# One store per combined tile instead of four, in a two-layer attention kernel

### Which function is being tuned?

```python
def _layer(x, cooccur, wq, bq, wk, bk, wv, bv, scale):
    q = x @ wq.T + bq
    k = x @ wk.T + bk
    v = x @ wv.T + bv
    att = jax.nn.softmax(jnp.einsum('ac,bc->ab', q, k) * scale, axis=-1)
    att = att + cooccur
    return jax.nn.relu(att @ v)
x1 = _layer(x, cooccur, wq0, bq0, wk0, bk0, wv0, bv0, scale) + (x @ wres.T + bres)
x2 = _layer(x1, cooccur, wq1, bq1, wk1, bk1, wv1, bv1, scale) + x1
out = _layernorm(x + x2, axis=-1)
```

### What does the change do?

The scratch gets the shape of a whole tile, and the tile is stored by one transfer, after its four chunks are combined. The four band reads follow when that store has landed; they read the same 2 KB pieces, now 8 KB apart in the scratch.

```diff
-        scratch = nc.dram_tensor("band_scratch", (SLOTS, CHUNKS, P, BANK), F32).ap()
+        scratch = nc.dram_tensor("band_scratch", (SLOTS, P, N), F32).ap()
...
-        bounced = [sem(f"bounced{i}") for i in range(CHUNKS)]
+        bounced = sem("bounced")
...
             def spread(n):
                 if n >= SLOTS:
                     sp.wait_ge(tile_turned, (n - SLOTS + 1) * GROUP)
+                sp.wait_ge(combined, (n + 1) * CHUNKS)
+                sp.dma_start(scratch[n % SLOTS], mix[:, n % SLOTS]).then_inc(bounced, DMA)
+                sp.wait_ge(bounced, DMA * (n + 1))
                 for i in range(CHUNKS):
-                    sp.wait_ge(combined, n * CHUNKS + i + 1)
-                    sp.dma_start(scratch[n % SLOTS, i], mix[:, n % SLOTS, i * BANK:(i + 1) * BANK])\
-                        .then_inc(bounced[i], DMA)
-                for i in range(CHUNKS):
-                    sp.wait_ge(bounced[i], DMA * (n + 1))
-                    sp.dma_start(band(bands, i)[:, n % SLOTS], scratch[n % SLOTS, i].rearrange("(b c) n -> c b n", b=BANDS))\
+                    part = scratch[n % SLOTS, :, i * BANK:(i + 1) * BANK]
+                    sp.dma_start(band(bands, i)[:, n % SLOTS], part.rearrange("(b c) n -> c b n", b=BANDS))\
                         .then_inc(banded[n % SLOTS], DMA)
```

### What does the profiler show before the change?

How to read it: one execution, slowest core, us unless ns; L and a number is a source line. 1 busy time by engine, 2 the same in 40 slices (tenths; PEclk the granted TensorE clock), 3 DMA queues, 4 the chain that set the end, 5 groups by cost and what they waited for, 6 DMA issues and landing times.

```text
span 503.8 us, 5890 instructions
## 1 busy us (share of the span) xinstructions
PE 458.9 (91%) x2028; PEld 372.8 (74%) x2028; DVE 349.9 (69%) x630; ACT 180.2 (36%) x278; POOL 158.8 (32%) x139
## 2 busy tenths in 40 slices
PE   6899989989999999986999989799989998797891
PEld 6788877878888888855887777688778887575681
DVE  3557887756688677786337796567788867687644
ACT  5443325335244333534413422334333433241430
POOL 2000002504343545455400000344435443455451
PEclk8899989999999999997999988899999999978797
DMA  8909999999999999995005999999999997999312
GB/s 276 210 33 269 272 249 261 253 253 244 225 268 266 261 266 246 265 269 110 0 1 157 245 262 259 262 256 261 254 268 261 259 257 210 266 264 246 105 28 56
DMA packets 51774, 109.27 MB, mean 217 GB/s; under 512 B 7836, under 2 KB 13856, under 8 KB 47648
## 3 DMA queue, kind: packets, MB, share of 16 engines
q1 hardware_dynamic: 50528, 108.29, 82.7%
q10 hardware_dynamic: 1152, 0.60, 0.5%
q0 software_dynamic: 64, 0.00, 0.0%
HBM read 73.21 MB, written 35.65 MB: 216 GB/s over the span
## 4 chain that ended last, share of the span: by engine, by line
PE 50%; DMA 23%; DVE 17%; issue 4%; SPq 3%; ACT 1%; POOLq 0%; DVEq 0%; POOL 0%
PE psum L906 20%; PE psum L926 19%; DMA band_scratch<-mix 13%; DMA bands<-band_scratch 7%; DVE mix L612 5%; PE psum L886 5%; DVE turned L632 4%; DVE chunk_max L590 3%; PE psum L859 2%; PE psum L876 2%; DMA turned<-x_columns 2%; PE psum L890 2%; DMA out<-y 1%; SPq L204 1%; ACT probs L412 1%
## 5 line engine op out<-in xcount | busy, mean ns | idle before, releaser
L287 POOL TENSOR_TENSOR ring<-turned,ring 128x512 fp32r<-128x512 f32 x112 | 146.2, 1333 | 315.0 <-ACT ring L406 315.0
L926 PE MATMUL psum<-ring,v_hl 128*128 128x512 f32 x768 | 186.2, 400 | 13.0 <-ACT ring L406 12.8
L906 PE MATMUL psum<-x_hl,q_hl 128*128 128x512 f32 x768 | 187.5, 401 | 9.8 <-ACT probs L412 9.8
L926 PEld LDWEIGHTS psum<-ring,v_hl 128*128 128x128 f32 x768 | 147.3, 194 | 47.5 <-issue 13.9
L906 PEld LDWEIGHTS psum<-x_hl,q_hl 128*128 128x128 f32 x768 | 148.1, 194 | 42.5 <-issue 11.4
L412 ACT ACTIVATE probs<-psum,exp_bias 128x2048 f32<-128x2048 f32 x32 | 63.1, 1970 | 140.6 <-DVE exp_bias L600 140.6
L406 ACT ACTIVATE ring<-turned 128x512 fp32r<-128x512 f32 x128 | 72.5, 623 | 101.1 <-DVE mix L612 42.1
L632 DVE STREAM_TRANSPOSE turned<-bands 128x512 f32<-128x512 f32 x128 | 79.6, 679 | 31.9 <-DMA bands<-band_scratch 31.8
L612 DVE SCALAR_TENSOR_TENSOR mix<-probs,inv_sum,mix 128x512 f32<-128x512 f32 x128 | 93.9, 796 | 2.0 <-DMA mix<-adj 0.9
L590 DVE TENSOR_REDUCE chunk_max<-psum 128x1 f32<-128x512 f32 x128 | 81.7, 678 | 16.0 <-PE psum L906 15.9
L605 DVE RECIPROCAL inv_sum<-row_sum 128x1 f32<-128x1 f32 x32 | 5.0, 155 | 44.0 <-ACT probs L412 44.0
(11 more groups left out here) (66 smaller groups left out, 162.8 us busy)
## 6 DMA issues: line engine op xcount, KB each, us to landing
mix<-adj SPq DMA_DIRECT2D x128, 256.0 KB, 6.8
band_scratch<-mix SPq DMA_DIRECT2D x128, 256.0 KB, 7.1
bands<-band_scratch SPq DMA_DIRECT2D x128, 256.0 KB, 4.2
turned<-x_columns SPq DMA_DIRECT2D x4, 512.0 KB, 7.5
y<-x_rows SPq DMA_DIRECT2D x24, 64.0 KB, 2.0
out<-y SPq DMA_DIRECT2D x24, 64.0 KB, 3.6
mix<-x_rows SPq DMA_DIRECT2D x8, 64.0 KB, 1.9
turned<-wq0T SPq DMA_DIRECT2D x1, 256.0 KB, 3.1
```

The lines of the kernel that those rows point to most:

```text
L287: pool.tensor_tensor(ring_block(jj, 1), turned_block(jj), ring_block(jj, 0).bitcast(F32), ALU.subtract).then_inc(pool_lo, 1)
L906: ins = nc.tensor.matmul(psum[:, c, :], q_hl[:, gg % 2, a, jc, t * P:(t + 1) * P], x_hl[:, b, jc, c * BANK:(c + 1) * BANK], start=(i == 0 ...
L926: ins = nc.tensor.matmul(z_ps[:, cc, :], v_hl[:, a, j, cc * P:(cc + 1) * P], ring[:, jj % RING, b], start=(j == 0 and b == 0 and a == 0), ...
```

### How fast was the old version?

| what | value |
|---|---|
| time, median of 3 runs | 507.37 us (506.86 to 508.26) |
| the profiled execution's own time | 505.56 us |
| its span in the profile | 503.8 us |
| TensorE busy (matmul) | 458.9 us, 91% |
| VectorE busy | 349.9 us, 69% |
| ScalarE, GpSimd busy | 180.2 us, 158.8 us |
| DMA moved | 109.27 MB, mean 217 GB/s |
| chain that ended last | TensorE 50%, DMA 23%, VectorE 17% |
| of it the store to scratch, the band reads | 13%, 7% |

### What was predicted before the run?

The prediction took the full DMA queue as the bound: 1.3 us dry queue plus 0.4 late start less 0.2 longer rows, 1.5 us over 26 tiles. 507 + 39 + 4 is 550, taken as 546 us, range 518 to 572.

### Did it help?

Change in run time: +16.3%.

The changed kernel takes 590.09 us (median of 4 runs, 586.94 to 591.55), the kernel before in the same session 507.12 us: a ratio of 1.1625, 95% interval 1.157 to 1.168. It is slower by 83 us, twice the loss that was forecast.

A forecast was written before the change was run, and what follows sets the result against it.

The forecast's parts named there:

- Direction and place: At the full DMA queue: one store per tile removes an overlap, the queue runs dry, the kernel gets slower; chance 0.87.
- a dry queue: Between the single store and the band reads: the store must land before reads are issued and begin, about 1.3 us a tile.
- The late start: At the store: it starts when the last combine ends, 149.20 instead of 147.29 us; about 0.4 us a tile stays.
- The last tile of each layer: At the end of each layer: the store's whole megabyte lies on the chain, adding about 2 us twice.
- the scratch was taken as neutral: In the scratch's new layout: the sum had no term for where the rows lie.
- The gain from longer rows: In the store of 8 KB rows: little expected, 0 to 0.4 us a tile; about 0.2 taken off the sum.

### Why was the prediction wrong?

**Direction and place: right.** The forecast said that one store per tile takes away an overlap, that the DMA queue was full and would now run dry, and that the kernel gets slower: 546 us, at most 572. It takes 590.09 us against 507.12. DMA was busy 0.99 to 1.01 of the time before and is 0.83 after, at the same 257 to 261 GB/s while busy.

**The main cause: the wait of the band reads for the whole store.** Put into the old kernel alone, with the old rows and the old scratch, this wait makes 563.39 us, a ratio of 1.1045: about 53 of the 83 us. Before, the reads of the first band were issued while the later pieces of the store still moved. With the wait, nothing stands in the queue behind the store.

**Its size: right in kind, too small.** The forecast priced a dry queue at 1.3 us a tile, for some 26 tiles, from the start and the landing of the quickest piece of the store. With the reads' wait alone no packet starts for 1.5 us in the hole that was measured, 0.6 us until the store's landing is seen and 0.9 us from the issue of the reads to their first packets: close to that price. But the rhythm (the time per tile) of layer 2 went from 12.05 to 13.88 us, 1.83 us more, and DMA stood at 0.87. In layer 1 the rhythm went from about 12.3 to 14.2. What the price left out, some 0.3 to 0.5 us a tile, fits the thinning out of the store and the climb of the reads on either side of the hole; no run separates the two. In all the forecast had 34 us for it, and 2 us more for the last tile of each layer, against 53. Of a DMA's fixed cost the Trainium skill (DMA: Bandwidth & Descriptors, section Anatomy of one DMA — SWDGE (gpsimd) path) says that most of it lies behind the last byte, in the confirmation by the memory written. On the transfers here, which SyncE issues, the trace does not bear that out: 0.6 us lie between the start of the store's last packets and its landing, and 0.9 us between the issue of the reads and their first packets.

**The late start: about right in sum, partly by luck.** The forecast gave 0.4 us a tile to the store's waiting for the last combine, some 10 us. With that wait alone the kernel took 518.79 us, a ratio of 1.0167: 8.5 us. But it is no 0.4 us a tile: the rhythm of layer 2 went from 12.05 to 12.15 us only, and 4.6 us were lost at one place in layer 1.

**The last tile of each layer: right.** The forecast gave it 2 us twice, for a whole megabyte whose landing lies on the chain. The last store of the two layers takes 7.38 and 3.84 us there, where the last piece took 4.82 and 1.99 us before.

**The step that failed outright: the scratch was taken as neutral.** The sum had no term for where the rows lie, only a small gain for longer rows. But with the late start and the reads' wait together the kernel takes 571.70 us (four stores) or 572.00 us (one store) with the old scratch, and 598.55 or 590.09 us with the new one. Band reads of 2 KB from every 8 KB begin slowly: 0.25 MB in their first 1.6 us instead of 0.41 MB, and the rhythm is 0.58 us a tile longer. This is about 19 us of the 83 in the kernel as changed. It decides the outcome: with one store into the old scratch the ratio is 1.1245, which on 507.12 us is 570 us, still under the 572 us that the forecast gave at most. Why such reads begin slowly stays open.

**The gain from longer rows: right to be small.** The forecast gave it 0.2 us a tile. One store instead of four saved about 6 us in the new scratch, and nothing in the old one, where its pieces stay 2 KB. The store moved near 400 GB/s before and after. The Trainium skill (DMA: Bandwidth & Descriptors, section Bandwidth) advises transfers of at least 1 MiB; by that rule the change should have helped. In this kernel 256 KB pieces behind one another in one queue already moved at that rate, so here the measurement decides against it.

Together: 53 us for the reads' wait, 8.5 us for the late start, about 19 us for the scratch, or 81 of 83 us.

### What carries over to other kernels?

Where a queue is full, ask of each transfer what stands behind it while its landing is waited for; a store that is read back should be cut so that its first piece can be read while its last still moves. Price a dry queue as the landing of one transfer plus the start of the next, and add the thinning out before it and the climb behind it: here 1.5 us without a packet went with 1.83 us a tile. When a transfer is made longer by laying its target out differently, look at who reads that target: here the new layout cost about 27 us with four stores, and one store of longer rows gave some 6 us of it back.

### What did the runs show of the hardware?

- Band reads of 256 KB that find their data as 2 KB in every 8 KB kept the DMA engines only 3 to 9 tenths busy for their first eight slices of 0.2 us, where stretches of 256 KB brought them to 9 tenths in the fifth and held them there. After that both move on at much the same rate, 210 to 230 GB/s.
- The store of 1 MB moved at about 400 GB/s with 2 KB and with 8 KB rows, while band reads and adjacency rows stayed near 230 GB/s with either.
- A full DMA queue is not yet a fast one: with the adjacency rows put behind the store, DMA was busy 0.98 of the time and moved 243 GB/s, where the kernel before moved 259 at 1.01. What lowers it stays open.
- Between a store and the reads that waited for it no packet started for much the same time with either scratch: 1.5 us (2 KB rows, old scratch) and 1.7 us (8 KB rows, new scratch), 0.9 us of it from the issue of the reads to their first packets.
- In the changed kernel, with more gaps in its work, TensorE was granted less: the mean clock of the span fell from 0.950 to 0.906, and the same 2028 matmuls were busy 475.0 instead of 458.9 us. It holds 10% of the chain that ended last, so this sets little of the time.
